# Wk's first load ahead of the router's on ACT's queue, and the router's product in slot 11

## The chip, the cores and the metric

One core of a Trainium2 chip runs the whole kernel. The metric is the device time of one execution in microseconds (us). The engines are TensorE (PE in the profile, PEld for its weight loads), VectorE (DVE), ScalarE (ACT), GpSimd (POOL) and SyncE (SP). SP and ACT also issue transfers.

## The reference

Sixteen sequences of 128 tokens, 1024 features. A gated cross attention is followed by a gated mixture of 64 small experts of rank 8:

```python
Q = einsum('btx,dx->btd', layernorm(x), Wq) + bq
K = einsum('bpx,dx->bpd', ctx, Wk) + bk
attn = softmax(einsum('btd,bpd->btp', Q, K) / 32)
x = x + tanh(g_xattn) * einsum('btp,bpd->btd', attn, ctx)
...
q = einsum('bsd,rd->bsr', layernorm(x), Wq_w)      # 16 router features
scores = einsum('bsr,er->bse', q, keys)            # 64 experts
# softmax over the 16 best scores, 0 for the others
z = einsum('bsd,nd->bsn', layernorm(x), A_w)       # 512 = 64 x 8
x = x + tanh(g_ffn) * einsum('bsn,on->bso', z * gate, B_w) * 2
```

## The kernel before

It folds weights first. M = Wq'Wk (centred on Wq's row means) makes the scores x M ctx', so that no Q or K is formed, and the router's two factors give one 1024 x 64 matrix R, by which x is multiplied together with A. Large products run in float32r with each operand split into a high and a low part, three products each (high x high, high x low, low x high). ACT writes the high part as a copy, DVE or POOL subtracts it from the raw data to get the low part.

Each engine's order is written out by hand, and semaphores carry all dependences. The stages, in TensorE's order:

1. *Warm-up and router* (L1479, L1483): ten products of ones, then R from `rw` (16 x 1024) and `kt` (16 x 64) into PSUM bank 7, eight products, each two records in the profile. DVE copies it to `r_rows` (L1086), SP stores it in `r_scratch` (L342).
2. *M* (L1512): two halves p of 512 columns, eight row blocks k of Wq and Wk each; 24 products for each block n = 8p + k into eight banks. For every k of the first half ACT sums Wq's rows in two halves (L713), splits Wk (`split_wk`, L692), and writes Wq's high part (L722); DVE forms the negative mean (L1074), adds to v (`add_to_v`: Wk times bq; L1066, L1068), writes Wq's low part (L1081) and adds to u (Wq times bk; L1087, L1089). SP waits for the low part and u two blocks back before it loads the next block of Wq.
3. *Fourteen slots* (L1544, `slot_chunk`): M times the context in seven products of half size for each of two halves of the tokens (P1, P7, P2, P6, P5, P4, P3 are slots 0 to 6 and 7 to 13). A slot has four chunks of 12 products; its right operand comes through `ring`, split chunk by chunk by ACT and DVE (`split_right`), into banks 0 to 3 in even slots and 4 to 7 in odd ones. The bias columns and rows (L1557, L1566) lie in slot 0. The results go to `g_scratch` in DRAM (L374).
4. *The first pair of sequences begins inside the slots*: after chunk 1 of slot 11 the scores of pair 0 (L1585) and the transposed bias term `ct`; ACT splits `art` (A and R side by side, `art_raw`), computes the softmax's exp (L822), and `ct` goes to `c_scratch`. After chunk 0 of slot 13 attention on pair 0 (L1609), which waits for DVE's updates of C21 (L1195).
5. *Eight pairs*: scores, attention, layernorm, experts (L1630), gate, output (L1649).

R is fetched for `art_raw` in slot 10 by SP out of `r_scratch` (L477), behind A (L472). SP works its list strictly in order; so do the ACT, DVE and POOL lists. `ident` and the bias vectors (`small`) come by one load each.

## Time and profile before

| | |
|---|---|
| median of 3 runs | 519.36 us (518.82 to 520.19) |
| profiled execution | 518.56 us |
| its span, first to last instruction | 516.8 us |
| mean granted TensorE clock | 0.993 |
| TensorE busy | 507.0 us |
| DVE busy | 344.5 us |
| ACT busy | 271.2 us |
| POOL busy | 264.0 us |
| DRAM read and written | 76.82 MB and 19.14 MB |

The profile is of one execution. Busy times of engines overlap; idle time of an engine that is not the bottleneck costs nothing. A timeline gives times from the span's start.

### The profile page before, as it was taken

Reading aid. Unit: us, or ns where it says so; the run is one execution under the profiler, and the core shown is the slowest. Engines: PE = TensorE matmul, PEld = TensorE weight load, DVE = VectorE, ACT = ScalarE, POOL = GpSimd, SP = SyncE. Lnnn points to the kernel's source line nnn. Section 1 sums busy time; section 2 is a strip of 40 time slices with the busy share of each in tenths; the row PEclk is TensorE's granted clock in tenths of the full one; section 3 lists DMA queues with packets and bytes.
Section 4 is the critical chain, followed back from the end, with each engine's and each line's share of the span. In section 5 each row is a group of like instructions: output and inputs, shape, how many; then the busy total and the mean of one; then the engine's idle time right before and its main releaser. Section 6 shows DMA issues by size and latency. Waiting matters only on the chain.

```text
span 516.8 us, 7763 instructions
## 1 busy us (share of the span) xinstructions
PE 507.0 (98%) x2799; PEld 444.3 (86%) x2799; DVE 344.5 (67%) x749; ACT 271.2 (52%) x500; POOL 264.0 (51%) x211
## 2 busy tenths in 40 slices
PE   8999999999999999999799999999999999999997
PEld 7888888887888888887689998999989899998986
DVE  4788637269999757987856855473654646545683
ACT  4664768646665446536564744445445354553420
POOL 2222447319587000049747574929659294783900
PEclk7999999999999999999999999999999999999999
DMA  5888780022276979797899541734719156230103
GB/s 168 275 259 299 271 306 0 0 82 82 82 238 201 313 282 344 254 309 270 298 345 332 177 149 41 261 131 148 256 62 304 74 169 231 84 120 22 61 22 143
DMA packets 52246, 96.47 MB, mean 187 GB/s; under 512 B 5200, under 2 KB 24928, under 8 KB 52080
## 3 DMA queue, kind: packets, MB, share of 16 engines
q1 hardware_dynamic: 50416, 90.39, 51.0%
q10 hardware_dynamic: 1792, 5.58, 3.3%
q8 instruction: 22, 0.36, 0.3%
q14 instruction: 16, 0.13, 0.1%
HBM read 76.82 MB, written 19.14 MB: 186 GB/s over the span
## 4 chain that ended last, share of the span: by engine, by line
PE 67%; DVE 18%; DMA 7%; issue 3%; ACT 3%; SPq 1%; ACTq 0%; DVEq 0%
PE ps L1630 19%; PE ps L1512 17%; PE ps L1649 13%; DVE ring L1036 6%; PE ps L1585 4%; PE ps L1609 4%; PE ps L1544 3%; PE ps L1618 2%; PE ps L1766 2%; DMA g_scratch<-a 2%; DVE cbuf L1206 2%; DVE a L1036 2%; DMA art_raw<-r_scratch 2%; DMA xbuf<-in_x 1%; PE ps L1638 1%
## 5 line engine op out<-in xcount | busy, mean ns | idle before, releaser
L1544 PE MATMUL ps<-ring,lhs 128*128 128x512 f32 x672 | 154.5, 390 | 1.0 <-DVE ring L1036 0.7
L1544 PEld LDWEIGHTS ps<-ring,lhs 128*128 128x128 f32 x672 | 125.7, 188 | 28.2 <-DVE ring L1036 1.1
L1630 PE MATMUL ps<-art,xnt 128*128 128x288 f32 x768 | 107.1, 297 | 0.5 <-DVE xnt L1036 0.4
L1630 PEld LDWEIGHTS ps<-art,xnt 128*128 128x128 f32 x768 | 103.3, 189 | 1.7 <-DVE xnt L1036 0.6
L1512 PE MATMUL ps<-wq,wk 128*128 128x512 f32 x384 | 90.1, 398 | 1.6 <-ACT wq L722 1.6
L1512 PEld LDWEIGHTS ps<-wq,wk 128*128 128x128 f32 x384 | 74.0, 193 | 17.4 <-ACT wk L692 1.7
L1649 PE MATMUL ps<-bt,zs 128*128 128x512 f32 x294 | 69.5, 390 | 0.0
L1649 PEld LDWEIGHTS ps<-bt,zs 128*128 128x128 f32 x294 | 54.6, 188 | 11.0
L566 POOL TENSOR_TENSOR lhs<-lraw,lhs 128x512 fp32r<-128x512 f32 x24 | 41.4, 1753 | 29.2 <-DVE lraw L1036 19.7
L1036 DVE TENSOR_TENSOR ring<-bq,ring 128x512 fp32r<-128x512 f32 x40 | 44.2, 1133 | 14.4 <-ACT ring L692 14.4
L566 POOL TENSOR_TENSOR wk<-wk_raw,wk 128x512 fp32r<-128x512 f32 x16 | 25.6, 1600 | 50.1 <-ACT wk L692 50.1
L566 POOL TENSOR_TENSOR cn<-cn_raw,cn 128x512 fp32r<-128x512 f32 x32 | 40.8, 1307 | 12.5 <-ACT cn L692 12.5
L566 POOL TENSOR_TENSOR a<-a,a 128x512 f32<-128x512 f32 x8 | 12.4, 1578 | 60.4 <-DVE a L1036 60.4
L692 ACT ACTIVATE ring<-bq 128x512 fp32r<-128x512 f32 x40 | 24.5, 626 | 32.1 <-PE ps L1544 31.8
L1036 DVE TENSOR_TENSOR xs<-ps,xs 128x512 f32<-128x512 f32 (+3 forms) x28 | 20.2, 726 | 24.7 <-POOL xs L566 14.8
L566 POOL TENSOR_TENSOR o_e<-o_u,o_e 128x512 f32<-128x512 f32 x6 | 7.7, 1286 | 50.0 <-DVE o_u L1036 50.0
L1238 DVE SCALAR_TENSOR_TENSOR xs<-ps,att_scale,xs 128x1024 f32<-128x1024 f32 x16 | 20.5, 1284 | 15.0 <-PE ps L1609 15.0
L1585 PE MATMUL ps<-gb,xt 128*128 128x128 f32 x256 | 30.0, 275 | 0.0
L692 ACT ACTIVATE xnt<-ps 128x512 fp32r<-128x512 f32 x32 | 17.4, 596 | 23.7 <-PE ps L1618 23.6
L1585 PEld LDWEIGHTS ps<-gb,xt 128*128 128x128 f32 x256 | 29.4, 192 | 0.1
L836 ACT ACTIVATE xn<-xs,x_mean 128x1024 f32<-128x1024 f32 x16 | 18.5, 1153 | 19.3 <-DVE x_mean L1241 19.3
L847 ACT ACTIVATE xn<-xs,x_shift,rs 128x1024 f32<-128x1024 f32 x15 | 18.6, 1242 | 17.6 <-DVE x_shift L1036 17.6
(160 smaller groups left out, 768.5 us busy)
## 6 DMA issues: line engine op xcount, KB each, us to landing
bq<-in_ctx_t SPq DMA_DIRECT2D x8, 1024.0 KB, 9.4
g_scratch<-a SPq DMA_DIRECT2D x8, 1024.0 KB, 8.2
xt<-in_x_t SPq DMA_DIRECT2D x8, 1024.0 KB, 7.1
gb<-g_scratch SPq DMA_DIRECT2D x8, 1024.0 KB, 9.2
xs<-in_x SPq DMA_DIRECT2D x16, 512.0 KB, 4.4
cn_raw<-in_ctx SPq DMA_DIRECT2D x16, 512.0 KB, 5.9
out_x<-xs SPq DMA_DIRECT2D x31, 256.0 KB, 2.0
xbuf<-in_x ACTq DMA_DIRECT2D x10, 512.0 KB, 3.9
```

The costliest lines, as they stand in the source:

```text
L566: return nc.gpsimd.tensor_tensor(out_, a, b, op)
L692: nc.scalar.activation(out_, in_, ACT.Copy).then_inc(sem_, 1)
L836: nc.scalar.activation(xn[:], x_of(p, i), ACT.Square, bias=x_mean[:, i:i + 1], accum_out=x_var[:, i:i + 1]).then_inc(sq_done, 1)
L847: nc.scalar.activation(xn_of(p, i)[:], x_of(p, i), ACT.Identity, bias=x_shift[:, i:i + 1], scale=rs2[:, i:i + 1]).then_inc(xn_set, 1)
L1036: return nc.vector.tensor_tensor(out_, a, b, op)
L1238: nc.vector.scalar_tensor_tensor(xj, ps[:, b:b + 2, :], att_scale[:, 1, i:i + 1], xj, ALU.mult, ALU.add, accum_out=x_sum[:, i:i + 1]).then ...
L1512: last = nc.tensor.matmul(ps[:, b, :], wk[:, n % 3, a, j * P:(j + 1) * P], wq[:, c, k, h * H2:(h + 1) * H2], start=(k == 0 and q == 0), st ...
L1544: last = nc.tensor.matmul(ps[:, s % 2 * 4 + b, :], lhs[m][:, a, k, b * P:(b + 1) * P], ring[:, k, c, :], start=(k == 0 and q == 0), stop=( ...
L1585: last = nc.tensor.matmul(ps[:, b, cols], xt[:, k, cols], gb[:, k, cols], start=(k == 0), stop=(k == KD - 1))
L1609: last = nc.tensor.matmul(ps[:, b + h, :], pt[:, a, i, :], c_t[:, c, h * H2:(h + 1) * H2], start=(q == 0), stop=(q == 2))
L1630: last = nc.tensor.matmul(ps[:, 2 * i + h, 0:ZC], xnt[i][:, a, k, :], art[:, c, k, h, :], start=(n < 2), stop=(n >= 46))
L1649: last = nc.tensor.matmul(ps[:, b, :], zs[:, Z_OF[m], a, k, :], bt[m][:, c, k, :], start=(k == 0 and q == 0), stop=(k == 1 and q == 2))
```

## The change

On ACT's queue the loads of `rw` and `kt` go, so Wk's first half row block is issued first. SP loads `kt` in its k = 0 step and `rw` in slot 9. The router's product moves from the start to slot 11, behind the transpose of `c_cols`, into bank 0. ACT copies its high part out of PSUM into `art` and DVE subtracts for the low part; `r_rows`, its store and the two loads back go. ACT and POOL then split only A in `art_raw`. ACT's and DVE's lists around slot 11 are rearranged, slot 12's first bank waits for the low part (`r_lo`). The warm-up has 14 products instead of 10, into bank 7, and block n = 0 runs all eight banks by part, as n = 1 does. In k = 0 DVE writes Wq's low part ahead of `add_to_v`. The bias rows follow the bias columns directly, two chunks earlier. SP stores `ct` in slot 13 instead of slot 11, behind the C21 store.

```diff
--- before.py
+++ after.py
@@ -136,7 +136,6 @@
         xn = at("xn", 108, [P, D])
         xn_last = at("xn_last", 128, [P, D])
         rw = at("rw", 108, [RD, D])
-        r_rows = at("r_rows", 92, [P, KD, 2, NE // 2])
         zs = at("zs", 112, [P, 7, 2, 2, P], f32r)
         zs_raw = at("zs_raw", 112, [P, 7, 2, 2, P])
 
@@ -217,7 +216,8 @@
 
         gb_in, xt_in = sem("gb_in"), sems("xt_in", 2)
         cn_in, xs_in = sems("cn_in", 2), sems("xs_in", 2)
-        art_in, r_done, r_set, ar_hi, ar_lo = (sem(n) for n in ("art_in", "r_done", "r_set", "ar_hi", "ar_lo"))
+        art_in, r_done, r_hi, r_lo, ar_hi, ar_lo = (
+            sem(n) for n in ("art_in", "r_done", "r_hi", "r_lo", "ar_hi", "ar_lo"))
         ct_done, ct_set, spill_st, cb_in = (sem(n) for n in ("ct_done", "ct_set", "spill_st", "cb_in"))
         bt_in, bt_hi, bt_lo = sems("bt_in", 7), sem("bt_hi"), sem("bt_lo")
         sc_done, cb_set, max_done, exp_done, pt_done, pt_hi, pt_lo = (
@@ -337,9 +337,9 @@
                         .then_inc(wq_in[k % 2][h], 16)
                 if k > 0:
                     load_wk(k)
+                else:
+                    sp.dma_start(kt[:], keys_t).then_inc(rk_in, 16)
                 if k == 2:
-                    sp.wait_ge(r_set, 1)
-                    sp.dma_start(r_d, r_rows[:].rearrange("p k h e -> p (k h e)")).then_inc(spill_st, 16)
                     sp.dma_start(ident[:], ident_d).then_inc(ident_in, 16)
 
             def load_b(pr, q):
@@ -462,6 +462,7 @@
 
                     sp.wait_ge(sl_done, Q4 * 9)
                     load_xt(0)
+                    sp.dma_start(rw[:], router_w).then_inc(rk_in, 16)
                     sp.wait_ge(t1_set, 2 * NPR)
                     sp.wait_ge(c11_st, 16)
                     sp.wait_ge(c21_st, 16)
@@ -472,10 +473,6 @@
                         sp.dma_start(art_raw[:, :, h, 0:NB // 2],
                                      a_t[:, h * NB // 2:(h + 1) * NB // 2].rearrange("(k p) n -> p k n", p=P))\
                             .then_inc(art_in, 16)
-                    sp.wait_ge(spill_st, 16)
-                    for h in range(2):
-                        sp.dma_start(art_raw[:, :, h, NB // 2:ZC],
-                                     r_d.rearrange("p (k h e) -> p k h e", k=KD, h=2)[:, :, h, :]).then_inc(art_in, 16)
                     sp.wait_ge(ring_lo, 4 * (7 + P5) + 4)
                     load_xt(1)
                 if s == 11:
@@ -485,13 +482,13 @@
                     sp.wait_ge(sc_done, 1)
                     load_cn(0, 1)
                     load_gb(1)
+                if s == 13:
                     sp.wait_ge(ct_set, 1)
                     sp.dma_start(c_d, ct[:]).then_inc(spill_st, 16)
-                if s == 13:
                     sp.wait_ge(sl_done, Q4 * 13)
                     load_bt(P5)
                     load_bt(P4)
-                    sp.wait_ge(spill_st, 32)
+                    sp.wait_ge(spill_st, 16)
                     load_cb(1)
                     sp.wait_ge(c22_st, 32)
                     load_xs(1, 0)
@@ -616,7 +613,9 @@
 
             for k in range(KD):
                 pool.wait_ge(ar_hi, k + 1)
-                tt(art[:, 1, k, :, :], art_raw[:, k, :, :], f(art[:, 0, k, :, :]), ALU.subtract).then_inc(ar_lo, 1)
+                tt(art[:, 1, k, :, 0:NB // 2], art_raw[:, k, :, 0:NB // 2], f(art[:, 0, k, :, 0:NB // 2]),
+                   ALU.subtract).then_inc(ar_lo, 1)
+
             split_cn(0, 1)
             split_cn(0, 0)
 
@@ -691,8 +690,6 @@
             def copy(out_, in_, sem_):
                 nc.scalar.activation(out_, in_, ACT.Copy).then_inc(sem_, 1)
 
-            act.dma_start(rw[:], router_w).then_inc(rk_in, 16)
-            act.dma_start(kt[:], keys_t).then_inc(rk_in, 16)
             act.dma_start(wk_raw[:, 0, :], wk_d[0:P, 0:H2]).then_inc(wk_in[0], 16)
             act.dma_start(small[:], smalls).then_inc(const_in, 16)
 
@@ -780,7 +777,6 @@
             act.wait_ge(s_raw, 1)
             for k in range(Q4):
                 split_left(P7, k, lraw[P7])
-            act.wait_ge(spill_st, 16)
             for b in range(8):
                 take_m(1, b)
 
@@ -858,7 +854,7 @@
 
             def split_art(ks):
                 for k in ks:
-                    copy(art[:, 0, k, :, :], art_raw[:, k, :, :], ar_hi)
+                    copy(art[:, 0, k, :, 0:NB // 2], art_raw[:, k, :, 0:NB // 2], ar_hi)
 
             for s in range(NS):
                 pr, m = divmod(s, 7)
@@ -877,7 +873,7 @@
                 if s + 1 < NS:
                     split_right(s + 1, 0)
                 if s == 11:
-                    act.wait_ge(art_in, 64)
+                    act.wait_ge(art_in, 32)
                     act.wait_ge(c_done, 15)
                     split_art(range(4))
                 if s == 12:
@@ -910,18 +906,21 @@
                     split_cn(0, 0)
                 if s == 11:
                     take_cb()
-                    split_art(range(4, 6))
-                    exp(0)
                     act.wait_ge(ct_done, 1)
                     nc.scalar.activation(ct[:], ps[0:NT, 1, 0:P], ACT.Identity, bias=uk[0:NT, KD:KD + 1])\
                         .then_inc(ct_set, 1)
-                if s + 1 < NS:
+                    split_right(12, 2)
+                    act.wait_ge(r_done, 1)
+                    copy(art[:, 0, :, :, NB // 2:ZC], ps[:, 0, :].rearrange("p (k c e) -> p k c e", k=KD, c=2), r_hi)
+                    split_art(range(4, 5))
+                    exp(0)
+                if s + 1 < NS and s != 11:
                     split_right(s + 1, 2)
                 if s < NT - XEARLY:
                     load_x(XEARLY + s)
                 if s == 11:
                     split_pt(0)
-                    split_art(range(6, KD))
+                    split_art(range(5, KD))
 
             def split_bt(m):
                 act.wait_ge(bt_in[m], 16)
@@ -937,7 +936,7 @@
             normalize(0, 1)
             split_bt(P4)
             split_cn(1, 1)
-            act.wait_ge(spill_st, 32)
+            act.wait_ge(spill_st, 16)
             split_xnt(0, 1)
             split_cn(1, 0)
 
@@ -1073,8 +1072,8 @@
                 dve.wait_ge(sum_done, 2 * k + 2)
                 nc.vector.tensor_scalar(neg_mean_w[:, k:k + 1], row_sum_w[:, k, 0:1], row_sum_w[:, k, 1:2], -1.0 / D,
                                         ALU.add, ALU.mult).then_inc(mean_done, 1)
-                dve.wait_ge(const_in, 16)
-                add_to_v(k)
+                if k > 0:
+                    add_to_v(k)
                 for h in range(2):
                     dve.wait_ge(wq_hi, 2 * k + h + 1)
                     cols = slice(h * H2, (h + 1) * H2)
@@ -1082,8 +1081,8 @@
                                                    f(wq[:, 0, k, cols]), ALU.add, ALU.subtract).then_inc(wq_lo, 1)
 
                 if k == 0:
-                    dve.wait_ge(r_done, 1)
-                    nc.vector.tensor_copy(r_rows[:].rearrange("p k h e -> p (k h e)"), ps[:, 7, :]).then_inc(r_set, 1)
+                    dve.wait_ge(const_in, 16)
+                    add_to_v(k)
                     nc.vector.tensor_scalar(acc_u[:], raw, bk_c[:, 0:1], None, ALU.mult).then_inc(u_acc, 1)
                 else:
                     nc.vector.scalar_tensor_tensor(acc_u[:], raw, bk_c[:, k:k + 1], acc_u[:],
@@ -1366,6 +1365,9 @@
                 if s == 11:
                     softmax_head(0)
                     dve.wait_ge(tanh_done, 1)
+                    dve.wait_ge(r_hi, 1)
+                    tt(art[:, 1, :, :, NB // 2:ZC], ps[:, 0, :].rearrange("p (k c e) -> p k c e", k=KD, c=2),
+                       f(art[:, 0, :, :, NB // 2:ZC]), ALU.subtract).then_inc(r_lo, 1)
                 if s + 1 < NS:
                     split_right(s + 1, 2)
                 if s == 11:
@@ -1475,24 +1477,15 @@
         @block.tensor
         def _(pe):
             pe.wait_ge(ones_set, 1)
-            for _ in range(10):
-                nc.tensor.matmul(ps[:, 6, 0:P], ones[:], ones[:], start=True, stop=True)
-
-            pe.wait_ge(rk_in, 32)
-            for c in range(KD):
-                last = nc.tensor.matmul(ps[:, 7, c * NE:(c + 1) * NE], rw[:, c * P:(c + 1) * P], kt[:],
-                                        start=True, stop=True)
-            last.then_inc(r_done, 1)
+            for _ in range(14):
+                nc.tensor.matmul(ps[:, 7, 0:P], ones[:], ones[:], start=True, stop=True)
 
             for p in range(2):
                 for k in range(KD):
                     n = p * KD + k
 
                     order = [(b, q) for b in range(8) for q in range(3)]
-                    if n == 0:
-
-                        order.sort(key=lambda bq_: (bq_[0] == 7, bq_[1]))
-                    if n == 1:
+                    if n < 2:
                         order.sort(key=lambda bq_: bq_[1])
                     for i, (b, q) in enumerate(order):
                         h, j = divmod(b, 4)
@@ -1505,8 +1498,6 @@
                             pe.wait_ge(wq_hi, 2 * k + h + 1)
                         if p == 0 and j == 0 and q == 1:
                             pe.wait_ge(wq_lo, 2 * k + h + 1)
-                        if n == 0 and b == 7 and q == 0:
-                            pe.wait_ge(r_set, 1)
                         if p == 1 and k == 0 and q == 0:
                             pe.wait_ge(mt_raw, b + 1)
                         last = nc.tensor.matmul(ps[:, b, :], wk[:, n % 3, a, j * P:(j + 1) * P],
@@ -1526,6 +1517,8 @@
                     pe.wait_ge(uv_set, 2)
                 else:
                     pr, m = divmod(s - 2, 7)
+                    if s == 12 and b == 0:
+                        pe.wait_ge(r_lo, 1)
                     if s == 12 and b == 1:
                         pe.wait_ge(ct_set, 1)
                     if s == 12 and b == 3:
@@ -1653,10 +1646,9 @@
 
             slot_chunk(0, 0)
             biases()
+            bias_rows()
             for k in range(1, Q4):
                 slot_chunk(0, k)
-                if k == 2:
-                    bias_rows()
             for s in range(1, NS):
                 for k in range(Q4):
                     slot_chunk(s, k)
@@ -1665,6 +1657,11 @@
                         scores(0)
                         pe.wait_ge(c_done, NT)
                         nc.tensor.transpose(ps[0:NT, 1, 0:P], c_cols[:], ident[:]).then_inc(ct_done, 1)
+                        pe.wait_ge(rk_in, 32)
+                        for c in range(KD):
+                            last = nc.tensor.matmul(ps[:, 0, c * NE:(c + 1) * NE], rw[:, c * P:(c + 1) * P], kt[:],
+                                                    start=True, stop=True)
+                        last.then_inc(r_done, 1)
                     if s == 11 and k == 3:
                         transpose_probs(0)
                     if s == 13 and k == 0:
@@ -1683,6 +1680,7 @@
                 q = p - 1
                 if p == 0:
                     pe.wait_ge(ar_lo, KD)
+                    pe.wait_ge(r_lo, 1)
                 experts_in(p, 0, range(0, 8))
                 if p == 1:
                     transpose_z(0, 0)
```

## Rows read from the trace of the kernel before

**Rows 1.** Page: busy us, share of the span, number of instructions.
```profile
PE 507.0 (98%) x2799; PEld 444.3 (86%) x2799; DVE 344.5 (67%) x749; ACT 271.2 (52%) x500; POOL 264.0 (51%) x211
```

**Rows 2.** Timeline, start: start us, us, engine, line, operation, [idle before <-releaser].
```profile
0.74 0.42 ACTq L694 DMA_DIRECT2D rw<-in_router_w  x1
...
0.99 3.94 PE L1479 MATMUL ps<-ones 128*128 128x128 f32 x20 [0.99 <-POOL ones L568]
...
1.65 0.44 ACTq L696 DMA_DIRECT2D wk_raw<-in_wk  x1
...
4.86 1.99 PE L1483 MATMUL ps<-kt,rw 16*128 16x64 f32 x16
5.16 0.18 ACT L713 ACTIVATION_READ_ACCUMULATOR sum_junk<-wq_raw 128x1 f32 x1
...
7.02 0.63 ACT L692 ACTIVATE wk<-wk_raw 128x512 fp32r<-128x512 f32 x1 [1.68 <-DMA wk_raw<-in_wk]
...
8.41 7.78 PE L1512 MATMUL ps<-wq,wk 128*128 128x512 f32 x21 [1.56 <-ACT wq L722]
```

**Rows 3.** Windows: stretch, its length, busy us of each engine, granted clock, DMA.
```profile
4.85:6.85 2.00, 2.00 (x17) 1.86 (x16) 0.21 (x1) 0.50 (x2) 0.00 (x0) 1.00 1.00 330
6.85:8.40 1.55, 0.00 (x0) 0.02 (x1) 0.71 (x1) 1.38 (x3) 0.67 (x1) 0.69 0.94 374
8.40:12.00 3.60, 3.59 (x9) 2.83 (x10) 3.60 (x5) 2.22 (x6) 1.89 (x2) 0.50 0.03 14
12.00:16.00 4.00, 4.00 (x14) 3.20 (x13) 3.83 (x6) 2.06 (x4) 0.00 (x0) 0.72 0.58 168
252.00:256.00 4.00, 1.43 (x6) 1.16 (x7) 3.83 (x5) 2.62 (x3) 4.00 (x4) 1.00 0.72 274
```

**Rows 4.** Timeline of DVE, blocks 0 and 2 and slot 0.
```profile
11.14 1.39 DVE L1087 TENSOR_SCALAR acc_u<-wq_raw,small 128x1024 f32<-128x1024 f32 x1
...
18.92 1.94 DVE L1081 SCALAR_TENSOR_TENSOR wq<-wq_raw,neg_mean_w,wq 128x512 fp32r<-128x512 f32 x2 [0.47 <-ACT wq L722]
...
100.30 1.23 DVE L1036 TENSOR_TENSOR v_split<-v_bc,v_split 128x1024 fp32r<-128x1024 f32 x1 [9.51 <-ACT v_split L692]
```

**Rows 5.** Timeline of PE, slots 11 to 13.
```profile
231.39 5.72 PE L1544 MATMUL ps<-ring,lhs 128*128 128x512 f32 x24
...
240.01 11.88 PE L1544 MATMUL ps<-ring,lhs 128*128 128x512 f32 x51 [0.36 <-DVE pt L1036]
254.57 3.05 PE L1609 MATMUL ps<-cn,pt 128*128 128x512 f32 x12 [2.68 <-DVE a L1195]
```

**Rows 6.** Timeline of ACT, slots 11 and 12.
```profile
236.20 0.40 ACT L822 ACTIVATE probs<-logits,neg_max 128x128 f32<-128x128 f32 x1 [0.92 <-DVE neg_max L1223]
...
236.89 0.19 ACT L822 ACTIVATION_READ_ACCUMULATOR probs<-logits,neg_max 128x1 f32 x1
...
239.17 0.61 ACT L692 ACTIVATE ring<-bq 128x512 fp32r<-128x512 f32 x1
...
248.54 1.06 ACT L692 ACTIVATE cn<-cn_raw 128x1024 fp32r<-128x1024 f32 x1 [4.16 <-DMA cn_raw<-in_ctx]
```

**Rows 7.** Timeline of DVE, slot 12.
```profile
240.95 1.88 DVE L1036 TENSOR_TENSOR ring<-bq,ring 128x512 fp32r<-128x512 f32 x1
```

**Rows 8.** Timeline of SP's queue, slot 13.
```profile
257.96 1.10 SPq L398 DMA_DIRECT2D c_bc<-c_scratch  x1
```

**Rows 9.** DMA issues of 236 to 276: xcount, KB each, median us to landing.
```profile
g_scratch<-a SPq DMA_DIRECT2D x3, 1024.0 KB, 6.9
...
c_scratch<-ct SPq DMA_DIRECT2D x1, 8.0 KB, 4.0
```

**Rows 10.** Timeline around pair 1's probabilities.
```profile
269.62 1.06 ACT L692 ACTIVATE cn<-cn_raw 128x1024 fp32r<-128x1024 f32 x1 [0.20 <-DMA cn_raw<-in_ctx]
...
274.59 0.19 ACT L822 ACTIVATION_READ_ACCUMULATOR probs<-logits,neg_max 128x1 f32 x1
...
275.19 0.38 PE L1600 MATMUL ps<-ident,probs 128*128 128x128 f32 x2
```

## The prediction

> **What bounds the kernel now.** I read the page's busy shares first: TensorE is busy for 98% of the span [rows 1]. So only three things can move the time: work that TensorE does more or less of, the few stretches in which it waits, and its clock. The list of waits and the timeline then name the waits: 1.56 us before the first product of Wq and Wk, at 8.41 [rows 2], 0.36 us at 240.01 and 2.68 us before the first attention product, at 254.57 [rows 5]. Everything else that waits, on whatever engine, is hidden behind TensorE.
>
> The start, read row by row: ACT's queue issues the router's weight at 0.74, the keys, and only at 1.65 the first half row block of Wk [rows 2]. TensorE warms up from 0.99, does the router's product at 4.86 and is done at 6.85. ACT has both row sums of Wq by 5.34, waits 1.68 us for Wk, splits it at 7.02, and 1.39 us after that (Wk's high part, then Wq's) TensorE starts. Wk's landing sets the start.
>
> The windows give the clock: full through the router's product, a mean of 0.69 over 6.85 to 8.40, 0.50 until 12.00, 0.72 over 12 to 16 [rows 3]. With two levels, 2.4 and 1.2 GHz, it fell at 8.40 - 1.55 x 0.31 / 0.5 = 7.44 and came back at 16 - 4 x 0.44 = 14.24. From 8.41 to 14.24 products ran at half speed: 5.83 / 2 = 2.9 us lost. What TensorE had done before the fall: 2.0 us of narrow products (16 rows, 64 columns) and 0.6 us of nothing. Idling alone did not cost it elsewhere: from 252 to 256, around the 2.68 us wait and between full-size products, the clock stayed at 1.00 [rows 3].
>
> **The change, part by part**, against the profiled execution's own 518.56 us (span 516.8 and 1.8 around it); the median of the three runs shown lies 0.80 above that.
>
> *Wk first.* Its issue moves from 1.65 to 0.74. With the same 5.34 us to landing (1.65 to 6.99) ACT's split would start at 6.1 and TensorE at 7.50. If Wk came with the first rows of Wq, ACT would be free for it at 5.36, right after the sums, and TensorE would start at 6.75. In between stands that Wk now shares the first microseconds with the two halves of Wq which ACT needs as well, while the router's weight no longer precedes it. I take 7.1, the middle: **-1.3 us**, bounds -0.9 and -1.66. The keys' issue on SP pushes the second row of Wq back by one issue of some 0.4 us; ACT turns to that row only after Wq's first high parts, and no wait for it is listed, so this is hidden.
>
> *Router's product out, four more warm-up products.* The warm-up's 20 records took 3.94 us; 28 take at most 5.5, so they end by 6.5, ahead of 7.1: hidden. They also replace the narrow products by full ones with a gap of 0.6 us or more (up to 1.5, if the later ones run at full clock) before real work. By the row at 252 to 256 such a gap keeps the clock: **-2.9 us**, bounds 0 and -2.9. It is the largest term and the least certain.
>
> *DVE at k = 0.* The copy of the router's rows goes, the low part of Wq comes ahead of Wk's contribution to v. Both let the loads of k = 2, which wait for u's first term (11.14 to 12.53 before) [rows 4], go out some 1.5 to 2.5 us earlier, and SP no longer stores the rows. That is needed: TensorE reaches k = 2 about 4.2 us earlier than its 22.2 (8.41, 24 products of 0.227 us for each of two k, and the 2.9), and the low part it wants came half way through 18.92 to 20.86 [rows 4], near 20, some 2.3 us ahead. 2.3 - 4.2 + 2.0 is about 0: I allow **+0.3 us**, bounds 0 and +1.5.
>
> *Bias rows earlier.* Their input, v's low part, is ready at 100.30 + 1.23 = 101.5 [rows 4]; in the new place TensorE asks for it after the bias columns, at about 102.9. The same four products, no wait: 0. If that cover of 1.4 us went, the loss would be its excess.
>
> *The router's product in slot 11.* Its 16 records cost 1.99 us at full clock [rows 2], now all on TensorE, between the transposes and chunk 2 at 231.39 [rows 5]: it ends at 233.4, chunk 2 at 236.1, chunk 3 at 238.8. ACT no longer waits for the rows from r_scratch but is queued behind chunk 2: ring part, copy of R, one art split, exp, at 0.55 + 0.5 + 0.55 + 0.88 (the last from its four records, 236.20 to 237.08) [rows 6]: exp is out at 238.7, just when TensorE wants to transpose the probabilities. DVE waits for ACT's copy until 237.3 and subtracts in 0.7; behind it stand ring chunk 2 (done about 239.5, wanted at 244.5) and the split of the probabilities (240.1, wanted at 241.1, so the 0.36 goes). R's low part, 238.0, is in time for slot 12 at 239.1. Then ACT splits three art parts before ring chunk 3 of slot 12, which starts at about 241.3 against 239.17; DVE ends its half at about 243.5 against 240.95 + 1.88 = 242.83 [rows 6, 7]. On that half waits SP's load of the context tile, on that load ACT for 4.16 us until 248.54 [rows 6], and behind this ACT's ring parts of slot 13, DVE's and the four updates of C21 that release TensorE at 254.57. This chain comes 0.7 us later, at 255.3. TensorE itself arrives about 1.3 us later, at 253, and waits 2.3 where it waited 2.68. So the long wait swallows most of the product: **+0.7 us**, bounds 0 (the chain not later) and +2.0 (nothing absorbed).
>
> *The store of ct moves behind the C21 store, and SP waits for it.* Before, it went out in slot 11, with nothing behind it that waited for its landing. Now SP issues it at about 257, two Bt loads after it, and then stands until it has landed: 4.0 us when the queues were quiet, 6.9 like the stores beside it [rows 9]. The broadcast of c, and x's and the context loads behind it, from 257.96 before [rows 8], go out some 3 to 6 us later. The 1 MB store and two loads still keep the DMA engines busy meanwhile, so I expect the context tile, which ACT took at 269.62 on landing, at most half a microsecond late; exp of pair 1 ends at 274.8 and TensorE asks at 275.19 [rows 10]: **+0.1 us**, bounds 0 and +3.
>
> Sum: -1.3 - 2.9 + 0.3 + 0.7 + 0.1 = -3.1 us, 515.5 against the profiled 518.56; with the 0.80 by which the median lies above, **516.3 us**.
>
> **Rivals.**
> 1. *The clock falls all the same.* For it: nothing in the profile shows TensorE keeping its clock through a gap so early, after so short a warm-up. Then -1.3 + 0.7 + 0.1 = -0.5 if the half-speed stretch costs as much as before, 518.9; about 517.5 if it costs half.
> 2. *Wk doesn't come earlier.* All issued transfers move over the same engines, and those were 0.94 to 1.00 busy from 4.85 to 8.40 [rows 3]; Wq's 1 MB is in front either way. TensorE starts at 8.41, after a gap of 2 us or more: with the clock lost +0.8, 520.2; kept, 517.5. Against it: moving an issue forward moves its place in the queue. The Trainium skill, "DMA: Bandwidth & Descriptors", section "Issuing engines are not separate DMA queues", speaks for it: transfers of all issuing engines interleave on the same 16, and a second issuer saves only issue time. By that rule Wk gains its 0.91 us of issue, and the sum is 0.4 us less good, 516.7; the busy shares agree.
> 3. *The router's product is paid in full*, because the context load or ACT's longer line in slot 11 is later than I think: +2.0 in place of +0.7, 517.6.
> 4. *Slower: SP's wait for ct.* If ct lands late and leaves the DMA engines empty, the context tile and the broadcast are late by as much, exp of pair 1 after them, and TensorE stops at 275. The margin is 0.4 us; each further microsecond is one. It turns the change slower by more than 0.3% from a landing that is 5 us worse than my 0.1 allows, some 521.
>
> **How the numbers follow.** Forecast 0.57, rivals 1 to 4 0.15, 0.09, 0.12, 0.07. 0.3% of 519.36 is 1.56 us, about what a measurement of this kernel can tell from no change. Faster, below 517.8: 0.53 of the forecast's 0.57, half of rival 3, and the milder halves of 1 and 2, 0.67. Slower, above 520.9: 0.05, nearly all from rival 4. The same: 0.28. Range: the low end takes a start at 6.75, no starving and the product wholly absorbed, 516.3 - 0.4 - 0.3 - 0.7 = 514.9; the high end reaches over rivals 1 and 3 to 518.9. The forecast's own range is 515.0 to 517.7.
>
> **What would show it.** Start: first product of L1512's line near 7.1, with Wk's split straight after the second row sum. Clock: 1.00 from 7 to 16; a 0.50 there is rival 1. Middle: 16 narrow records of 2.0 us before slot 11's chunk 2, no stop at slot 12's first banks, the wait before the first attention product shorter but still there. Later: SP's broadcast of c after 260 and no TensorE wait at the transposes of pair 1. The prediction is wrong if TensorE starts after 7.6, shows half clock after its start, or shows a new wait of over a microsecond anywhere.

## The result and the profile after

The changed kernel took 513.92 us (median; 513.46 to 516.31, 7 executions), the kernel before beside it 519.22 (517.33 to 521.06): ratio 0.9915, 95% interval 0.9887 to 0.9943. That is below the range given, 514.9 to 518.9. Two later series of the same kernel gave 515.89 (ratio 0.9949, 0.993 to 0.9967) and 515.00 (0.9936, 0.9912 to 0.996), both inside it. So by the ratios the change is worth 0.5 to 0.9%, 2.6 to 4.4 us; the forecast was 3.1. Why one kernel gives three such medians is what most of the experiments went into. One execution of all those below, of the kernel with the shorter warm-up, took 852.03 us at a mean clock of 0.557 and enters no ratio.

The profiled execution took 516.31 us (span 514.5, 2.3 less than before), so it is one of the long ones: it lies 2.4 us above its median, where the profiled execution of the kernel before lay 0.8 below the median shown with it. Its start, in the timeline of TensorE and ACT:

```profile
0.99 5.35 PE L1481 MATMUL ps<-ones 128*128 128x128 f32 x28 [0.99 <-POOL ones L565]
...
4.81 0.63 ACT L710 ACTIVATE sum_junk<-wq_raw 128x512 f32<-128x512 f32 x1 [1.86 <-DMA wq_raw<-in_wq]
...
5.69 0.63 ACT L710 ACTIVATE sum_junk<-wq_raw 128x512 f32<-128x512 f32 x1 [0.16 <-DMA wq_raw<-in_wq]
6.23 0.19 ACT L710 ACTIVATION_READ_ACCUMULATOR sum_junk<-wq_raw 128x1 f32 x1
6.32 0.61 ACT L691 ACTIVATE wk<-wk_raw 128x512 fp32r<-128x512 f32 x1
...
7.69 4.57 PE L1503 MATMUL ps<-wq,wk 128*128 128x512 f32 x19 [1.35 <-ACT wq L719]
```

ACT splits Wk at 6.32 straight behind the second sum, without waiting; before, it waited 1.68 us for Wk [rows 2]. But the sums themselves are late: done at 6.42 instead of 5.34, since ACT now waits 1.86 us for Wq. TensorE starts at 7.69 instead of 8.41. The windows (columns as in [rows 3]), of the start and of the time around the first attention product:

```profile
6.00:8.00 2.00, 0.65 (x6) 0.45 (x4) 0.63 (x2) 2.00 (x5) 0.99 (x1) 1.00 0.94 375
8.00:12.00 4.00, 4.00 (x19) 3.31 (x18) 3.96 (x6) 3.06 (x8) 2.02 (x2) 1.00 0.10 37
12.00:16.00 4.00, 4.00 (x20) 3.30 (x19) 3.50 (x6) 2.15 (x6) 0.00 (x0) 1.00 0.91 307
...
250.00:252.00 2.00, 1.29 (x3) 1.02 (x4) 1.97 (x3) 0.84 (x1) 2.00 (x3) 0.72 0.64 249
252.00:254.00 2.00, 2.00 (x6) 1.62 (x5) 0.47 (x1) 0.00 (x0) 2.00 (x2) 0.50 0.55 211
```

At the start the clock now holds: 1.00 where [rows 3] has 0.50, and 19 matmul records in 8 to 12 us. In its place it falls at 251, to 1.2 GHz. TensorE's timeline shows what went before:

```profile
94.84 2.88 PE L1537 MATMUL ps<-ring,lhs 128*128 128x512 f32 x12
...
100.49 34.85 PE L1537 MATMUL ps<-ring,lhs 128*128 128x512 f32 x153
...
222.98 3.73 PE L1578 MATMUL ps<-gb,xt 128*128 128x128 f32 x32
...
226.97 1.99 PE L1662 MATMUL ps<-kt,rw 16*128 16x64 f32 x16
228.89 5.75 PE L1537 MATMUL ps<-ring,lhs 128*128 128x512 f32 x24
234.47 0.38 PE L1593 MATMUL ps<-ident,probs 128*128 128x128 f32 x2
234.62 13.88 PE L1537 MATMUL ps<-ring,lhs 128*128 128x512 f32 x60
250.71 4.61 PE L1602 MATMUL ps<-cn,pt 128*128 128x512 f32 x12 [2.21 <-DVE a L1194]
```

The wait of 0.36 us of [rows 5] is gone, the one before attention is 2.21 us instead of 2.68, and the twelve records behind it take 4.61 us instead of 3.05. Measured from slot 0's first product to the scores of pair 0 the slots take 128.14 us; before it was 129.25 (98.32 to 227.57). From the scores to attention it is 27.73, before 27.00 (227.57 to 254.57). So 2.3 us come together as: TensorE's start 0.72 earlier, 2.76 from the clock in M (slot 0 starts 3.48 earlier), 1.11 in slots 0 to 11, less 0.73 up to attention, less 1.56 for its slow records.

### The profile page after: what moved, and what is told of

The parts are those of the page before. It is cut to its first block, busy times and chain, and to the rows that moved or that the text cites. A ratio compares the mean times of both kernels' runs of the same rounds, so it can differ in the third digit from the quotient of the medians.

```text
span 514.5 us, 7777 instructions
## 1 busy us (share of the span) xinstructions
PE 506.5 (98%) x2807; PEld 445.1 (87%) x2807; DVE 338.8 (66%) x749; ACT 271.4 (53%) x501; POOL 260.8 (51%) x211
## 4 chain that ended last, share of the span: by engine, by line
PE 92%; DVE 5%; ACT 1%; DMA 1%; issue 1%; SPq 0%; DVEq 0%; ACTq 0%
PE ps L1537 27%; PE ps L1623 19%; PE ps L1503 17%; PE ps L1642 13%; PE ps L1578 5%; PE ps L1602 4%; PE ps L1611 2%; PE ps L1764 2%; PE ps L1631 1%; DVE ring L1035 1%; DMA wq_raw<-in_wq 1%; DVE a L1181 1%; DVE a L1187 1%; DVE xs L1237 1%; PE ps L1662 0%
## 5 line engine op out<-in xcount | busy, mean ns | idle before, releaser
L1503 PE MATMUL ps<-wq,wk 128*128 128x512 f32 x384 | 87.3, 389 | 1.3 <-ACT wq L719 1.3
L1503 PEld LDWEIGHTS ps<-wq,wk 128*128 128x128 f32 x384 | 72.0, 188 | 16.4 <-ACT wk L691 1.5
L563 POOL TENSOR_TENSOR lhs<-lraw,lhs 128x512 fp32r<-128x512 f32 x24 | 38.8, 1651 | 29.9 <-DVE lraw L1035 16.1
L1035 DVE TENSOR_TENSOR ring<-bq,ring 128x512 fp32r<-128x512 f32 x40 | 41.4, 1067 | 12.8 <-ACT ring L691 12.7
```

The lines of the kernel that those rows point to most:

```text
L563: return nc.gpsimd.tensor_tensor(out_, a, b, op)
L1035: return nc.vector.tensor_tensor(out_, a, b, op)
L1503: last = nc.tensor.matmul(ps[:, b, :], wk[:, n % 3, a, j * P:(j + 1) * P], wq[:, c, k, h * H2:(h + 1) * H2], start=(k == 0 and q == 0), st ...
```

## Experiments

Each was timed in five rounds; the ratio is to the kernel before, with its 95% interval. The experiments fall into four series on four chips; the kernel before, timed in each, had medians of 518.64, 518.05, 518.19 and 518.66 us.

**The changed kernel again, twice.** No edit.

> The changed kernel unaltered, beside the kernel before. Theory 1 (clock): the kernel before loses about 2.9 us at half clock at its start in each execution, and both kernels lose about 1.5 us more in those executions in which the clock falls after the wait in slot 13. Then executions of the changed kernel fall into a group with mean granted clock 1.000 near 513.7 us and one at 0.996 to 0.997 near 516.2, and the kernel before has none at 1.000. Theory 2 (work): the gain over the forecast is 1 us or more of waits in the slots that is there in each execution, and the executions of the changed kernel differ by less than 1 us when the start of the matrix M's products is the same.

> Kernel: the changed kernel itself, once more, beside the next one. Expected by either theory: two groups, 513.4 to 515 us at a mean clock of 0.999 or more and 516.2 to 516.7 at 0.996 or 0.997; so far 12 and 7 executions.

Measured: 515.89 (513.45 to 516.68, 12 executions) and 515.00 (513.37 to 518.64, 12). Of all 31 executions 11 have a mean clock of 0.996 or 0.997: ten at 516.19 to 517.56 and one at 518.64. The other 20 have 0.999 or 1.000, and 19 of them lie at 513.37 to 515.55 (one at 516.44). All three profiles taken show the 2.2 us wait (2.20 to 2.26) and the slow attention records, so the executions at 0.996 or 0.997 are put down to that loss. The 20 are not one group either: 11 lie at 513.37 to 514.00 and eight at 514.72 to 515.55. None of them was profiled. The median depends on how many executions fall into each group.

The expectation had no execution of the kernel before at 1.000. In fact five of the 35 beside the changed kernel are at 0.999 or 1.000 (516.88 to 518.64), and 21 of the 98 in the four series. Whether those keep their clock at the start, or lose it where the mean does not show it, as the narrow warm-up below seems to, stays open.

**Bias rows alone, added to before; taken back in after.**

```diff
 biases()
+bias_rows()
 for k in range(1, Q4):
     slot_chunk(0, k)
-    if k == 2: bias_rows()
```

> The kernel before with the bias rows moved up behind the bias columns, and nothing else. The profile of before has a wait of 0.67 us on a ring part at 126 us and the slots up to slot 11 took 1.1 us longer than after the change. Theory 1 (the bias rows were late and held ACT, so a ring part came late): faster by 0.7 to 1.1 us, no wait of TensorE between 100 and 227 us. Theory 2 (the slots got shorter because less moves at the start and everything downstream has more slack): no change, within 0.3 us, the wait still there.

> The changed kernel with the bias rows back behind chunk 2 of slot 0. Theory 1 (moving them was worth the 1.1 us by which the stretch from slot 0 to the scores shrank): the stretch is 129.2 us again instead of 128.1, with a wait on a ring part near 123 us; 1.1 us slower in executions of like clock. Theory 2 (the stretch shrank because of the earlier start): it stays at 128.1.

Measured: alone 516.64, ratio 0.9972 (0.9953 to 0.9992), faster; taken back 517.23, 0.9985 (0.9965 to 1.0005). From slot 0 to the scores the profiles take 128.09 and 130.34 us, against 129.25 and 128.14 with the rows at the other place. So the move, to which the prediction gave 0, is worth 1.1 us in the profiles. The reason stands in ACT's timeline, before:

```profile
109.62 1.03 ACT L692 ACTIVATE v_bc<-ps 128x1024 f32<-128x1024 f32 x1 [6.30 <-PE ps L1566]
...
110.54 1.14 ACT L692 ACTIVATE ring<-a 128x512 fp32r<-128x512 f32 x2
```

and after:

```profile
100.69 1.03 ACT L691 ACTIVATE v_bc<-ps 128x1024 f32<-128x1024 f32 x1 [0.85 <-PE ps L1559]
103.42 0.63 ACT L691 ACTIVATE ring<-a 128x512 fp32r<-128x512 f32 x1 [1.70 <-PE ps L1537]
```

ACT's copy of the bias rows waited 6.30 us for TensorE, and the ring parts of slot 1 stood in its queue behind it. They came out together, DVE and POOL fell behind, and DVE's parts for slot 2 met POOL's splits of `lhs`. DVE, before and then after:

```profile
124.75 5.17 DVE L1036 TENSOR_TENSOR ring<-bq,ring 128x512 fp32r<-128x512 f32 x3
```

```profile
120.11 2.98 DVE L1035 TENSOR_TENSOR ring<-bq,ring 128x512 fp32r<-128x512 f32 x3
```

POOL's splits run until 129.4 before and 121.3 after. In the first, TensorE waits 0.67 us for a ring part at 126.57; in the second, nothing. (The profile with the rows taken back shows the 0.67 us again and, besides, 1.0 us at 187 us that no event explains, "issue" in the list of waits. Without this 1.0 its 130.34 would be 129.3, as before. The third profile of the changed kernel has the same 1.0.)

**Narrow products back in the warm-up; a shorter warm-up; the router's operands first again** (edits abridged; the shorter warm-up has ten products and nothing narrow).

```diff
-for _ in range(14): matmul(ones 128 x 128)
+for _ in range(10): matmul(ones 128 x 128)
+for _ in range(KD): matmul(ones 16 x 128, ones 16 x 64)     # a_narrow only
```

```diff
+act.dma_start(rw[:], router_w)      # a_rwfirst only; SP's load of kt goes,
+                                    # its load of rw in slot 9 stays
+act.dma_start(kt[:], keys_t)
 act.dma_start(wk_raw[:, 0, :], wk_d[0:P, 0:H2])
```

> The changed kernel with ten full warm-up products and then eight narrow ones (16 rows, 64 columns, on ones) in place of fourteen full ones: the work of TensorE before the first product of M is like that of the kernel before, but Wk still comes first. Theory 1 (the narrow products don't hold the clock): the granted clock falls to 0.50 near the start of M's products, slower than the changed kernel by 1.7 to 3 us. Theory 2 (what counted was the gap of idling, or Wk's late landing): the clock stays at 1.00 and the time is that of the changed kernel within 0.3 us.

> The changed kernel with ten warm-up products instead of fourteen and nothing narrow behind them. The warm-up ends at about 5 us instead of 6.3, and TensorE idles 2.7 us instead of 1.3 until M's products at 7.7. Theory 1 (the longer warm-up bridges to real work): the clock falls in most executions, 1.7 to 3 us slower. Theory 2 (only the narrow products mattered and idling is harmless): the time of the changed kernel within 0.3 us in the median.

> The changed kernel with the loads of the router's weight and the keys put back ahead of Wk on ACT's queue (the weight is loaded a second time in slot 9, so 64 KB more move). Theory 1 (the order on ACT's queue is worth what the two profiles show, 8.41 against 7.69): M's products start 0.7 us later, near 8.4, and the time is 0.7 us longer. Theory 2 (Wk's landing was not what set the start after the change: ACT's two row sums of Wq did, which came later because Wk shares the engines with Wq): M's products start within 0.2 us of 7.7 or earlier. Either could also cost the clock if the gap behind the warm-up grows: then 1.7 us more and a 0.50 in the profile.

Measured: 517.65 (0.9987, 0.9961 to 1.0012), 517.65 (0.9988, 0.9968 to 1.0007), 517.52 (0.9992, 0.9965 to 1.0019): each takes back most of the gain, and none can be told from the kernel before. TensorE's timeline with narrow products:

```profile
5.56 3.67 PE L1483 MATMUL ps<-ones 16*128 16x64 f32 x16
9.16 15.15 PE L1505 MATMUL ps<-wq,wk 128*128 128x512 f32 x56
```

The 16 records take 3.67 us instead of 1.99, although TensorE never stood still, and 8 to 12 us holds 13 records where the changed kernel has 19. Both are slower than at full clock, the first near half its rate. Yet the windows show a granted clock of 1.00 here; that the clock had fallen is concluded from the rates alone. M starts at 9.16 and slot 0 at 98.50, 3.66 later. The short warm-up, in the timeline and the windows:

```profile
7.80 16.41 PE L1503 MATMUL ps<-wq,wk 128*128 128x512 f32 x65 [2.88 <-ACT wq L719]
```

```profile
8.00:10.00 2.00, 2.00 (x5) 1.60 (x6) 2.00 (x4) 2.00 (x6) 0.40 (x1) 0.50 0.09 37
```

Here the clock fell at a wait of 2.88 us, and slot 0 starts at 96.36, 1.5 later. With the router's operands first the row sums are done at 5.40 again, ACT waits 1.47 us for Wk, M starts at 8.25, 0.56 later, the clock falls too after a wait of 2.05 us, and slot 0 starts at 97.00. So Wk's place in the queue is worth 0.6 us directly, and Wq's lateness comes with the new order of the loads. The four more full products matter for both reasons: behind ten of them a narrow stretch and an idle one each cost the clock. But the length of a wait alone does not decide: behind fourteen, the 2.05 us lost the clock, while a wait of 2.02 us in one of the versions below (late attention, bias rows late) kept it. And narrow products do not always cost it: with only the bias rows moved, the router's product stands at its old place (2.31 us), M follows 0.17 us behind it at 8.04, and that profile shows 1.00 and 17 records in 8 to 12 us. It also shows what DVE's new order at k = 0, which it lacks, is for: TensorE stops there once in M:

```profile
19.91 10.32 PE L1512 MATMUL ps<-wq,wk 128*128 128x512 f32 x43 [0.66 <-POOL wk L566]
```

**Seven eighths of the router's product left out.**

```diff
-for c in range(KD):
+for c in range(1):
```

> The changed kernel with one of the eight router products in slot 11; seven eighths of R are left out, so its outputs are not the reference's. Seven eighths of 1.99 us are 1.74 us of TensorE's work. Theory 1 (the long wait swallows most of the product's price, as forecast): attention starts 0.3 to 0.7 us earlier after the scores than the 27.7 us of the changed kernel, and its wait grows by about 1.1 us. Theory 2 (the release of attention hangs on TensorE's own progress in slots 11 and 12, so nothing is swallowed): it starts 1.3 us or more earlier, with the wait at 2.2 us as before.

Measured: 513.11 (511.96 to 515.17, 6), ratio 0.9899 (0.9873 to 0.9925). From the scores to attention 24.97 us instead of 27.73: 2.76 less for 1.57 us of product. The wait before attention was not longer by what TensorE came earlier, it was shorter: 1.03 us, by a race that is taken up below. Beside a version whose wait is as short (1.15; the last experiment, 26.66 us from scores to attention) the difference is 1.69. So the product is not swallowed; the chain ahead of attention moves with TensorE.

**Attention one chunk later; then with the product made twice, with the bias rows late, with `ct` stored in slot 11.**

```diff
-if s == 13 and k == 0:
+if s == 13 and k == 1:
```

> The changed kernel with the attention of pair 0 after chunk 1 of slot 13 instead of chunk 0, so that TensorE has 2.7 us of products to do while it would wait 2.2 us. Theory 1 (the wait of 2.2 us and, in some executions, a fall of the clock behind it are both still paid after the change): no wait over 0.5 us at that place, no execution with a clock of 0.996 or 0.997 from a fall there, faster than the changed kernel by 0.7 us or more in the median; the first transposes of the normed x, which come 2.7 us after attention instead of 8, may take up to 1.3 us of it back. Theory 2 (the fall of the clock has nothing to do with that wait): the share of executions with a lower clock stays, the median moves by less than 0.5 us.

> Kernel: the changed kernel with attention on pair 0 after chunk 1 of slot 13, run again beside the three that follow, which differ from it in one thing each. The changed kernel's executions fell into two groups some 2 us apart, as the clock stayed at 1.00 or fell after the 2.2 us wait ahead of attention; this version has no such wait. Theory (that wait was the cause of the groups): no execution below a mean clock of 0.999, all within half a microsecond of 513.9, ratio to the kernel before 0.988 to 0.993. Rival (the six executions seen so far were lucky): a second group near 516.

> Kernel: as the first of this call, with the router's eight products made twice (the same values again into the same places), 2.0 us more on TensorE in slot 11. The first has no wait ahead of attention, and 1.49 us of wait later, before the transposes of the layernorm, that starts from attention's end. Theory (nothing swallows the product: what follows in slots 11 to 13 is set by TensorE itself): 2.0 us slower, about 515.9. Rival (later work in slots 11 to 13 is set by DVE, ACT and the transfers, as the prediction has it, so that most of a longer product is hidden): 0 to 0.7 us slower, 513.9 to 514.6.

> Kernel: as the first of this call, with the bias rows two chunks later, where the kernel before had them. Theory (DVE's split of the bias rows' data and its ring parts come in an order that makes TensorE wait once in slot 1, 0.67 us or more): 1.0 to 2.2 us slower than the first, about 515 to 516, with no clock group to blur it. Rival (the prediction's 'the same four products, no wait: 0'): within 0.3 us of 513.9.

> Kernel: as the first of this call, with ct stored in slot 11 as in the kernel before, ahead of the context loads, so that SP doesn't wait for its landing in slot 13. Theory (SP's wait is hidden: the broadcast of c and the loads behind it are in time either way): within 0.3 us of 513.9; c's broadcast leaves about 1.5 us earlier, and no wait of TensorE changes by more than 0.3 us. Rival (the wait costs something by holding up the loads behind it): 0.5 us or more faster. Second rival (the store in slot 11 holds SP up until ACT has written ct, and with it the load of the context tile that ACT needs): slower by 0.5 us or more.

Measured: 513.85 (513.76 to 513.99, 6; 0.9907, 0.9887 to 0.9927), again 514.31 (513.78 to 514.58, 6; 0.992, 0.9895 to 0.9945). None of these 12 executions is below 1.000. TensorE in the first:

```profile
250.96 2.88 PE L1602 MATMUL ps<-cn,pt 128*128 128x512 f32 x12
253.68 5.60 PE L1537 MATMUL ps<-ring,lhs 128*128 128x512 f32 x24
260.77 1.07 PE L1611 MATMUL ps<-ident,xn 128*128 128x128 f32 x8 [1.49 <-ACT xn L843]
```

Attention doesn't wait at all; one chunk fewer now covers the layernorm behind it, so 1.49 us of wait stands there instead, and the clock holds through it.

`ct` stored early: 513.96 (513.77 to 514.8, 6), no difference, though the broadcast of c leaves at 254.10 instead of 256.10. SP's wait costs nothing that can be measured.

Bias rows late: 516.38 (515.03 to 519.34, 12), 2.1 slower; the profile has the ring wait of 0.67 us and 0.9 us of the unexplained kind, so the median may overstate the move. Two of the 12 are at 0.997 (518.70 and 519.34), where the expectation had no such group; where their clock fell is not known.

Product twice: 517.73 (517.25 to 519.38, 12), 3.4 us slower where 2.0 had been expected, and all 12 executions between 0.992 and 0.997. TensorE and its windows:

```profile
226.92 4.72 PE L1662 MATMUL ps<-kt,rw 16*128 16x64 f32 x32
231.57 8.00 PE L1537 MATMUL ps<-ring,lhs 128*128 128x512 f32 x24
```

```profile
227.00:229.00 2.00, 2.00 (x19) 2.00 (x19) 1.97 (x4) 0.63 (x2) 2.00 (x2) 1.00 0.93 272
229.00:231.00 2.00, 2.00 (x14) 2.00 (x13) 0.48 (x2) 0.00 (x0) 1.69 (x2) 0.64 0.97 363
231.00:233.00 2.00, 2.00 (x7) 1.61 (x7) 0.00 (x0) 0.00 (x0) 0.00 (x0) 0.50 0.88 292
```

The clock falls inside a stretch of narrow products after 220 us of full work, with TensorE busy all the time; the chunks behind it take 8.00 us instead of 5.75. Single, the same product keeps it.

**What decides the wait.** In slot 13 DVE's last ring part and POOL's first split of a B block come within 0.1 us of each other. After, DVE and POOL in the timeline:

```profile
246.95 2.38 DVE L1035 TENSOR_TENSOR ring<-bq,ring 128x512 fp32r<-128x512 f32 x2
```

```profile
247.45 3.01 POOL L563 TENSOR_TENSOR bt<-bt_raw,bt 128x512 fp32r<-128x512 f32 x2 [0.97 <-ACT bt L691]
```

In eight more profiles the two stand side by side in this way, and the pattern is the same: the two ring parts take 2.38 to 2.42 us where POOL starts 0.45 to 0.56 us behind the first of them, ahead of its end, and 1.28 where it starts 0.58 to 0.71 behind. One line makes POOL always second:

```diff
+pool.wait_ge(ring_lo, 4 * 14)
 split_bt(P1)
```

> Kernel: the changed kernel; POOL waits for DVE's last ring part of slot 13 before its first Bt split, which it started at 247.45, 0.1 us ahead of that part. Theory (POOL and DVE get in each other's way: the ring part takes 1.77 us if POOL's split runs first and 0.68 if not, which makes TensorE's wait ahead of attention 2.2 or 1.0 us, and only the longer wait costs the clock): in the profile the last two ring parts take 1.28 us together, not 2.38, TensorE waits about 1.0 us, attention's records take 3.05 us, and no execution lies in the upper group: all 12 or fewer at a clock of 0.999 or more, median 513.4 to 514. Rival (the ring part is slow for another reason, such as the transfers of the time): the wait stays 2.2 us and the groups stay as they are. Second rival (wait and clock are not tied): a wait of 1.0 us, but executions at 0.996 all the same.

Measured: 513.78 (513.39 to 514.87, 6; ratio 0.991, 0.988 to 0.994), all at 0.999 or 1.000, beside the changed kernel's 515.00 on the same chip, where four of 12 lost their clock. Six executions alone could be chance; with the late attention (twice, and with `ct` early) they are 24, none below 0.999, against 11 of the changed kernel's 31. DVE, POOL and TensorE:

```profile
246.90 1.28 DVE L1036 TENSOR_TENSOR ring<-bq,ring 128x512 fp32r<-128x512 f32 x2
```

```profile
248.26 6.30 POOL L563 TENSOR_TENSOR bt<-bt_raw,bt 128x512 fp32r<-128x512 f32 x5 [1.83 <-ACT bt L692]
```

```profile
249.56 3.01 PE L1603 MATMUL ps<-cn,pt 128*128 128x512 f32 x12 [1.15 <-DVE a L1195]
```

The ring parts take 1.28, the wait is 1.15 instead of 2.21, attention's records 3.01, and the slow group is gone. Its span, 511.7, is 5.1 us below that of before: 3.48 until slot 0 (7.71 and 94.84), 1.19 in the slots, 0.34 up to attention. The Trainium skill, "SBUF — State Buffer", section "Who interferes with whom", says that a VectorE instruction with two inputs in SBUF contends with a GpSimd instruction that reads SBUF, for a shared port pair that works as an exclusive lock, and that the order of issue decides who is blocked. The rows agree: DVE's pair is 1.1 us longer when POOL's split has begun ahead of its second part. In two profiles the short wait came up unforced, 1.03 us without most of the router's product and 0.93 us with the router's operands first, both with a pair of 1.28 us and attention records of 3.05. The second:

```profile
251.50 3.05 PE L1602 MATMUL ps<-cn,pt 128*128 128x512 f32 x12 [0.93 <-DVE a L1194]
```

This and the later attention beat the kernel before; between their medians no difference can be told, and the two weren't run together. Against the changed kernel this one's median is 1.2 us lower on the same chip, with ratios whose intervals overlap.

## Why the prediction failed

*Wk first, -1.3 at 7.1: mis-sized, 0.72 at 7.69.* Wk did come early enough not to be waited for, but at the cost of Wq: the sums end 1.1 us later. The prediction named the sharing and still took the middle; by its own sign, a start after 7.6, it was wrong here. Rival 2's start of 7.50, worked out beside the Trainium skill's rule that all issuers' transfers interleave ("DMA: Bandwidth & Descriptors", "Issuing engines are not separate DMA queues"), was nearer; the late Wq agrees with that rule.

*Clock, -2.9: the size held.* 2.76 in the profile, and the three variants of the start lost 1.4 to 2.2 us of it again in theirs. The reason given, narrow products replaced by full ones, is only part of it: idle time behind a short warm-up does the same, and a narrow product with M straight behind it did not.

*Starving at k = 2, +0.3: 0.* The list of waits has nothing there. That DVE's new order was needed holds: without it, and with the clock kept, TensorE stopped for 0.66 us at 19.91, though for Wk's low part and not for Wq's.

*Bias rows, 0: wrong, -1.1.* The step asked when TensorE's operands are ready, and not what was queued behind ACT's copy of the result. It also rested on a list of three waits that left out the 0.67 us on DVE's ring part at 126.57, which is the price.

*Router's product, +0.7 as "the long wait swallows most of the product": the size fits the profile's +0.73, the mechanism failed.* Against the kernel with only the bias rows moved, whose wait is the same 2.20 us, the stretch from scores to attention grew by 1.28 (26.45 to 27.73): 1.92 of product, 0.2 at its edges, less 0.7 at the probabilities, more than the 0.36 listed. Nothing of it went into the wait. The step took the context load as a fixed time that TensorE runs towards; after the change ACT waits 1.37 us for that load instead of 4.16, and what releases attention is DVE's ring parts and updates of C21, which follow TensorE: without most of the product the last two ring parts start 1.69 us earlier, at 245.26 instead of 246.95.

*`ct`, +0.1: right in effect.* SP stores it at 252.40 and broadcasts c at 256.86, before the 257.96 of [rows 8] and not after 260 as forecast; storing it early changed nothing.

*The steps that decided* are two. The bias rows' 1.1 us were put at nothing. And the wait before attention, "2.3 where it waited 2.68", was taken as one number and its clock as safe, by the 2.68 us that had kept 1.00. It is 2.2 or about 1.1, by which of POOL and DVE comes first, and the long one cost the clock in every profile of the changed kernel. The range's low end, 514.9, has room for neither. In the profile with the short wait forced the span is 5.1 us shorter and not 3.1: the slots give 1.2, and up to attention 0.34 is gained where 0.7 had been charged.

The 0.80 by which the median lay above the profiled execution was carried over too. After the change the median lies 2.4 below it: the profiled execution gained only 2.3 us, less than forecast, and the median 5.3, more. A third of the changed kernel's executions end at 516 to 518, near the forecast 516.3, and most at 513.4 to 515.5; that the first seven had a median below the range, and the next two series not, looks like chance, as two of seven, five of 12 and four of 12 lost their clock. What the 20 executions that kept their clock did is inferred, as none was profiled: the 11 near 513.4 to 514.0 agree with the forced short wait, four of whose six lie there. The eight near 515 may have had the long wait without the loss, which two variants' profiles show, or the stall at 187 us; that stays open.

One sum of the chances is off: for "faster" 0.53 + 0.06 + 0.12 is 0.71 and not 0.67.

## What to carry to other kernels

When an instruction is moved earlier on the engine that sets the end, look at who copies its result and at what is queued behind that copy; the gain may be there. Before a wait is written into a sum as a number, look for two engines that meet within a tenth of a microsecond ahead of it: such a wait can have two values, and the median of a few executions depends on which comes up more often. A short wait between full products may cost more as clock (1.56 us here) than the time it lasts longer (1.1).

## What the runs showed of the hardware

The clock fell to 1.2 GHz with TensorE busy throughout, inside the doubled product of 16 rows, after 220 us of full work. A wait of 2.20 to 2.26 us before attention cost 1.56 us more in clock in three profiles of the changed kernel and in the one with the bias rows alone (4.60 or 4.61 us of attention records). It cost nothing in two variants (bias rows taken back, 2.20, and narrow warm-up, 2.25: 3.02 and 3.05 us of records), and longer waits cost nothing in the kernel before (2.68) and with the short warm-up (2.65), so the length of the wait alone doesn't decide. The four that lost the clock began attention at 250.67 to 251.99 us, the four that kept it at 252.91 to 254.57; no run varied that alone. The stall of 0.9 to 1.2 us at 186 to 188 us appears in four profiles, of four kernels, behind no event that the profile shows; its cause stays open.
